# Attention and the first feed-forward put into one block, with the preparation of weights spread over TensorE, GpSimd and ScalarE

## The chip, the cores and the metric

The kernel runs on one core of one Trainium2 chip. The metric is the device time of one execution in microseconds (us). Below, PE is TensorE, DVE is VectorE, ACT is ScalarE, POOL is GpSimd and SP is SyncE, whose queue issues the DMAs.

## The reference

Two layers of a transformer whose normalisations are scaled and shifted by a condition, on x of 4 batches x 512 tokens x 256 features. In what follows a batch is one of these four.

```
x = x + ga * attention0(h)          # 16 heads of 128, causal, alibi
h = layernorm(x) * (1 + cb) + sb
amp = sigmoid(h @ amp_w + amp_b);  ph = tanh(h @ ph_w + ph_b) * pi
h = (cos(ph) + sin(ph)) * amp
for l in range(2):
    e = h @ ent_w[l] + ent_b[l];  ent = e @ ent_pw[l] + ent_pb[l]
    h = layer_norm(h + ent, ln3_g[l], ln3_b[l])
    h = layer_norm(h + sum_p((h @ path_w[l][p] + path_b[l][p]) * mod[l][p]), ln4_g[l], ln4_b[l])
x = x + gb * h
x = x + ga1 * attention1(layernorm(x) * ..)      # one head of 256
x = x + gb1 * ffn1(layernorm(x) * ..)            # weights looked up in a table of 16
```

## The kernel before, in words

Every product of matrices is made of 16-bit parts: each factor is split into a high and a low part ("hi", "lo"), ACT writes the high part, DVE or POOL the low one, and PE makes three products instead of one. The program is a row of blocks. In each block every engine has its own list of instructions, which wait for each other on semaphores; between two blocks all engines meet at a barrier.

- Block 1, attention of layer 0: 64 steps, one for each batch and head, and two closing steps. In step n PE makes the scores of head n, the output product of head n-2 (L1236, "wo") and the context of head n-1 (L1251, from `turned`, which SP's transposing DMAs write). In the closing steps 64 and 65 the context product, `ctx_hi` (ACT, L846), `ctx_lo` (DVE, L1059) and the output product follow each other. DVE also decodes the weights of the last feed-forward, a piece a step (`decode_hot`, `decode_add`, L1014 and L1023); the last four pieces stand in the closing steps, ahead of the reading of the output sums (L1026).
- Block 2, feed-forward of layer 0 and the projections of layer 1. First the preparation: `z(b)` is PE's product of a batch with amp_w and ph_w (24 matmuls of 512 columns), `z_act(b)` its sigmoids and tangents on ACT, `wrap(b)` brings the tangents into the range of the sine (DVE), `sine(b)`, `sine_times(b)`, `sine_hi(b)`, `sine_lo(b)` follow. Beside it four stage weights are made: `stage_w(0)` and `stage_w(2)` are the products ent_w x ent_pw in 32 bits, `weight`, `weight_centre`, `weight_hi`, `weight_lo` take out the mean and split them, and `stage_row(i)`, `bias_row(i)`, `row_mean(i)`, `row_lo(i)` do the same for the four rows of biases. Then 16 units u = 0 to 15: stage u // 4 of batch u % 4. A unit is four tiles of 128 tokens on PE (L1693), each of six products with the stage weight and two products with one row of ones for the bias (`brow_hi`, `brow_lo`); `statistics(u)` on DVE, the inverse root on POOL, `xn_hi` on ACT, `low(u)` on DVE, and two transposing DMAs into `fT` for the next stage. The last stage ends in `gated(u)` and an addition to x.
- Still in block 2, the normalisation `ln2` of layer 1 (class LayerNorm: `normalise`, `modulate`, `inverse`, `split_lo`) and `projections(b)`.
- Block 3 and those behind it: attention and feed-forward of layer 1.

The order of work on each engine is written out by hand. An engine does nothing while the head of its list waits.

## Time and profile before

| | |
|---|---|
| Median of 3 runs | 979.88 us (979.46 to 980.03) |
| The profiled execution's own time | 984.56 us |
| Its span | 982.8 us |
| PE busy, share of the span | 902.3 us, 92% |
| DVE | 754.3 us, 77% |
| ACT | 597.5 us, 61% |
| POOL | 639.7 us, 65% |
| Granted TensorE clock, mean of the span | 0.964 |
| PE busy from 50 to 600 us | 530.34 of 550 us |

Block 1 ends at 616.4 us, block 2 at 808.4 us of the span. "Busy" leaves out waiting. The granted clock is 1.0 where TensorE has its full speed and 0.5 where it has half of it, and a mean over a stretch lies between them.

### The profile page before, as it was taken

The numbers are of one execution on the slowest core, as the hardware profiler recorded it, in microseconds if no ns is written. First come the engines' busy times: TensorE is split into PE (matmuls) and PEld (weight loads), VectorE is DVE, ScalarE is ACT, GpSimd is POOL, SyncE is SP. The second block draws the span as 40 slices with busy tenths as digits, with TensorE's granted clock in tenths as the row PEclk, the third lists the DMA queues.
The fourth block names the chain that finished last, engine by engine and source line by source line (L and its number), as shares of the span: only waits on it lengthen the run. The fifth ranks groups of instructions, "written<-read, shape, count | busy, mean of one in ns | idle before, by whom it ended". The sixth has DMA issues, their size and how long they took to land. (4 is left out here: it accounts for less than half of the span.)

```text
span 982.8 us, 16859 instructions
## 1 busy us (share of the span) xinstructions
PE 902.3 (92%) x5465; PEld 521.8 (53%) x5465; DVE 754.3 (77%) x1827; ACT 597.5 (61%) x1396; POOL 639.7 (65%) x802
## 2 busy tenths in 40 slices
PE   6998999999999999999999995997995888969998
PEld 4654556655565655565555653553553444534555
DVE  6778998898898889988988887554879766774322
ACT  4788778768768876787676872473340345524231
POOL 2668889989899998998898893311522523265321
PEclk9899999999999999999999997898997799989999
DMA  9455556434343444434443463200871004320001
GB/s 334 151 125 140 130 112 143 102 74 81 73 78 67 81 81 76 71 75 77 76 78 63 81 130 91 107 1 1 161 127 40 1 1 76 66 53 0 22 21 43
DMA packets 223562, 81.34 MB, mean 83 GB/s; under 512 B 215620, under 2 KB 215800, under 8 KB 222840
## 3 DMA queue, kind: packets, MB, share of 16 engines
q1 hardware_dynamic: 223480, 80.33, 38.0%
q8 instruction: 41, 0.67, 0.3%
q14 instruction: 41, 0.34, 0.1%
HBM read 25.74 MB, written 2.12 MB: 28 GB/s over the span
## 5 line engine op out<-in xcount | busy, mean ns | idle before, releaser
L767 POOL TENSOR_TENSOR parts<-prob,parts 128x512 f16<-128x512 f32 (+3 forms) x256 | 247.0, 984 | 10.5 <-ACT parts L854 0.3
L761 POOL TENSOR_SCALAR prob<-prob,sinv 128x512 f32<-128x512 f32 (+3 forms) x256 | 154.4, 603 | 67.9 <-DVE sinv L1063 47.8
L863 ACT ACTIVATE prob<-prob,smin 128x512 f32<-128x512 f32 (+3 forms) x256 | 140.5, 550 | 49.0 <-DVE smin L1044 48.8
L854 ACT ACTIVATE parts<-prob 128x512 f16<-128x512 f32 (+3 forms) x256 | 119.9, 468 | 57.6 <-POOL prob L761 49.8
L1044 DVE CUSTOM_DVE_ANT_0 prob<-bank,alibi 128x512 f32<-128x512 f32 (+3 forms) x256 | 110.9, 485 | 18.8 <-PE bank L99 11.8
L1251 PE MATMUL bank<-turned,v_hi 128*128 128x128 f16 (+3 forms) x512 | 105.1, 306 | 9.3 <-DMA turned<-parts 8.6
L99 PE MATMUL bank<-hT_hi,wqk_hi 128*128 128x512 f16 x256 | 98.0, 383 | 0.4 <-DVE hT_lo L535 0.3
L99 PE MATMUL bank<-hT_lo,wqk_hi 128*128 128x512 f16 x256 | 98.0, 383 | 0.0
L99 PE MATMUL bank<-hT_hi,wqk_lo 128*128 128x512 f16 x256 | 98.0, 383 | 0.0
L1014 DVE TENSOR_SCALAR onehot<-idx,entry,lutb 128x1072 f16<-128x1072 f16 x120 | 83.2, 734 | 0.1
L99 PE MATMUL bank<-k_hi,q_hi 128*128 128x512 f16 (+3 forms) x256 | 74.3, 303 | 6.3 <-DVE q_lo L973 6.2
L973 DVE SCALAR_TENSOR_TENSOR q_lo<-bank,bcol,q_hi 128x512 f16<-128x512 f32 x64 | 47.8, 748 | 39.9 <-ACT q_hi L831 39.6
L1236 PE MATMUL bank<-wo_hi,ctx_hi 128*128 128x256 f16 x256 | 70.5, 275 | 8.6 <-DVE ctx_lo L1059 5.6
L1251 PE MATMUL bank<-turned,v_lo 128*128 128x128 f16 (+3 forms) x256 | 78.1, 305 | 0.0
L99 PE MATMUL bank<-k_lo,q_hi 128*128 128x512 f16 (+3 forms) x256 | 77.5, 303 | 0.0
L99 PE MATMUL bank<-k_hi,q_lo 128*128 128x512 f16 (+3 forms) x256 | 74.0, 302 | 0.0
L1236 PE MATMUL bank<-wo_hi,ctx_lo 128*128 128x256 f16 x256 | 70.7, 276 | 0.0
L1236 PE MATMUL bank<-wo_lo,ctx_hi 128*128 128x256 f16 x256 | 70.6, 276 | 0.0
L747 POOL TENSOR_TENSOR alibi<-dist,slopes 128x512 f32<-128x512 f32 x64 | 66.3, 1036 | 0.1
L846 ACT ACTIVATE ctx_hi<-bank,bcol 128x512 f16<-128x512 f32 x64 | 43.4, 679 | 29.8 <-PE bank L1251 29.2
L1251 PEld LDWEIGHTS bank<-turned,v_hi 128*128 128x128 f16 x512 | 46.1, 99 | 27.1 <-DMA turned<-parts 14.8
L2168 POOL TENSOR_TENSOR mT_lo<-prod,mT_hi 128x512 f32 (+3 forms) x24 | 27.6, 1155 | 46.7 <-ACT mT_hi L2189 46.7
(298 smaller groups left out, 2376.9 us busy)
## 6 DMA issues: line engine op xcount, KB each, us to landing
turned<-parts SPq DMA_TRANSPOSE x272, 2.9
stage<-in_wqk SPq DMA_DIRECT2D x8, 512.0 KB, 4.2
...
```

What stands on the lines that cost most here:

```text
L99: ins = pe.matmul(out, a, b, start=(i == 0), stop=(i == len(terms) - 1), **kw)
L747: g.tensor_tensor(alibi[slot][:], dist[:], slopes[:, ds(head, 1)].broadcast_to([P, S]), ALU.mult).then_inc(s_alibi, 1)
L761: g.tensor_scalar(part, part, sinv[:, t:t + 1], PS, ALU.mult, ALU.mult).then_inc(s_norm, 1)
L767: g.tensor_tensor(prob_part(1, t), prob[:, SOFF[t]:SOFF[t] + (t + 1) * P], prob_part(0, t), ALU.subtract).then_inc(s_plo0, 1)
L846: act.activation(ctx_hi[:], ctx_bank[:, :], ACT.Identity, bias=bcol[:, ds(2 * H + out_h, 1)]).then_inc(s_chi, 1)
L854: act.activation(prob_part(0, t), prob[:, SOFF[t]:SOFF[t] + (t + 1) * P], ACT.Copy).then_inc(s_phi0, 1)
L863: act.activation(part, part, ACT.Exp, bias=smin[:, t:t + 1], scale=-1.0, accum_out=ssum[:, t:t + 1]).then_inc(s_exp, 1)
L973: v.scalar_tensor_tensor(q_lo[:], q_bank[:, :], bcol[:, ds(head, 1)], q_hi[:], ALU.add, ALU.subtract).then_inc(s_qlo, 1)
L1014: v.tensor_scalar(out, idx16[:, r * DCHUNK:(r + 1) * DCHUNK], entry[:, ds(m, 1)], lutb[:, 1 + part, ds(m, 1)], ALU.is_equal, ALU.mult).the ...
L1044: v.tensor_tensor_reduce(prob[:, SOFF[t]:SOFF[t] + w], score_out[t], alibi[r % 2][:, S - w:S], 1.0 / (WS * WS), 3e38, ALU.add, ALU.min, sm ...
L1236: ins = pe.matmul(oa[t // 2][:, (t % 2) * D:(t % 2 + 1) * D], ch[:, t * P:(t + 1) * P], wh[:, out_h, :], start=(out_first and t % 2 == 0 a ...
L1251: ins = pe.matmul(ctx_bank[:, j * P:512], vp[:, slot, j, col:col + HD], turned_part(part, j), start=(j == 3 and i == 0), stop=(j == 0 and ...
```

## The change

Blocks 1 and 2 become one block: there is no barrier between them, and each engine goes on as its own waits allow. With that:

- PE makes `stage_w(0)` in pieces within steps 63, 64 and 65, ahead of and behind the output product, and then `z(0)`, `z(1)`, the transposes of the last batch, `z(2)`. `stage_row(2)` and `stage_row(3)` move from in front of unit 0 to in front of unit 2.
- The bias sums ent_b x ent_pw, on PE eight products for each of two rows, are made on POOL (`ent_products`) and only summed over partitions on PE.
- DVE decodes two of the last four pieces in step 64, the third between `wrap(1)` and `wrap(2)`, the fourth behind `wrap(3)`.
- The two bias rows of a stage are joined into one tile of two partitions by a small DMA (`join_row`), so that a tile needs one bias product instead of two.
- The parts of wqkv of layer 1 (`wq1`) are made in six pieces within units 6 to 12 by POOL and ACT; before, ACT and DVE made them behind unit 11 and behind `ln2`.
- The statistics of `ln2` for batches 0 and 1 stand in front of `statistics(15)` on DVE, and ACT does their scaling; `ln2` uses four banks.

```diff
-            self.xq, self.tq, self.banks = xq, tq, banks
+            self.xq, self.tq, self.banks = xq, tq, banks if len(banks) == 4 else 2 * list(banks)
...
-        def normalise(self, v, b0):
+        def statistics(self, v, b0, negative=None):
...
-                combine_stats(v, self.stats, b, (TB + 5) * b + TB, EPS).then_inc(self.vareps, 1)
+                combine_stats(v, self.stats, b, (TB + 5) * b + TB, EPS, negative).then_inc(self.vareps, 1)
+
+        def normalise(self, v, b0):
+            self.statistics(v, b0)
...
+    ln2 = LayerNorm("ln2", xq3, tq3, bank[2:4] + bank[6:8], 1, CA, SA)
...
+    W_OUT = {NSTEP - 1: (0, 5), NSTEP: (7, 13), NSTEP + 1: (15, 18)}
+    W_CTX = {NSTEP - 1: (5, 7), NSTEP: (13, 15)}
...
+            def join_row(i):
+                sp.wait_ge(s_rlo, i + 1)
+                sp.dma_start(brow[1:2, i, :], brow_lo[:, i, :]).then_inc(s_brow[i], 16)
+            join_row(0)
+            join_row(1)
+            sp.wait_ge(s_wlo2, 3 * KT)
+            turn(0)
+            join_row(2)
+            join_row(3)
+            for u in range(1, B):
+                turn(u)
...
+            def ent_products(l, half):
+
+                done = ENT_OPS * l + 3 * half
+                if l or half:
+                    g.wait_ge(s_entsum, done)
+                four = slice(4 * half, 4 * half + 4)
+                bias = cols[:, C_ENTB + l * EC + 4 * half:C_ENTB + l * EC + 4 * half + 4]
+                g.tensor_tensor(ent4, entpw[l][:, four, :], bias.unsqueeze(2).broadcast_to([P, 4, D]), ALU.mult
+                                ).then_inc(s_entsum, 1)
+                g.wait_ge(s_entsum, done + 1)
+                g.tensor_tensor(ent4[:, 0:2, :], ent4[:, 0:2, :], ent4[:, 2:4, :], ALU.add).then_inc(s_entsum, 1)
+                g.wait_ge(s_entsum, done + 2)
+                if half == 0:
+                    g.tensor_tensor(ent_sum[l], ent4[:, 0, :], ent4[:, 1, :], ALU.add).then_inc(s_entsum, 1)
+                else:
+                    for i in range(2):
+                        if i:
+                            g.wait_ge(s_entsum, done + 3)
+                        g.tensor_tensor(ent_sum[l], ent_sum[l], ent4[:, i, :], ALU.add).then_inc(s_entsum, 1)
+            g.wait_ge(s_alo, 2)
+            g.wait_ge(s_ent[0], 64)
+            ent_products(0, 0)
+            ent_products(0, 1)
...
+            ent_products(1, 0)
...
+                if WFIRST <= u < WFIRST + WPIECES:
+                    j = u - WFIRST
+                    g.wait_ge(s_wq1, 32)
+                    g.tensor_scalar(wq1_piece(wq1, j), wq1_piece(wq1, j), -WS if j < 2 else WS, 1.0, ALU.mult, ALU.mult
+                                    ).then_inc(s_wscaled, 1)
+                if WFIRST < u <= WFIRST + WPIECES:
+                    j = u - WFIRST - 1
+                    g.wait_ge(s_whi3, j + 1)
+                    g.tensor_tensor(wq1_piece(wq1_lo, j), wq1_piece(wq1, j), wq1_piece(wq1_hi, j), ALU.subtract
+                                    ).then_inc(s_wlo3, 1)
+                if u == NU - 2:
+                    ln2.inverse(g, 0)
+                    for b_ in range(2):
+                        g.wait_ge(ln2.rstd, b_ + 1)
+                        part = slice(b_ * TB, (b_ + 1) * TB)
+                        g.tensor_tensor(mean[:, part], mean[:, part], rstd[:, part], ALU.mult).then_inc(s_nmr2, 1)
...
+                if n == NSTEP + 1:
+                    weight(1)
+                    weight(3)
+                    act.preload_act_table(ACT.Sigmoid)
...
+            weight(0)
+            z_act(0)
+            weight_hi(1)
+            weight_hi(3)
+            z_act(1)
+            weight_hi(0)
...
+            sine_hi(2)
+            sine(3)
+            weight(2)
+            sine_hi(3)
+            weight_hi(2)
...
+                if u == 0:
+                    bias_row(2)
+                    bias_row(3)
+                if WFIRST <= u < WFIRST + WPIECES:
+                    j = u - WFIRST
+                    act.wait_ge(s_wscaled, j + 1)
+                    act.activation(wq1_piece(wq1_hi, j), wq1_piece(wq1, j), ACT.Copy).then_inc(s_whi3, 1)
...
+            for b in range(2):
+                act.wait_ge(s_nmr2, b + 1)
+                for t in range(TB):
+                    i = b * TB + t
+                    act.activation(xq3[b][:, t, :], x[:, i, :], ACT.Identity, bias=mean[:, i:i + 1],
+                                   scale=rstd[:, i:i + 1]).then_inc(ln2.xn, 1)
...
-                if last:
-                    for r_ in (2 * r, 2 * r + 1):
-                        decode_hot(NSTEP + r_, LUTN - 1, r_)
-                        decode_add(NSTEP + r_, LUTN - 1, 0, r_)
-                        decode_add(NSTEP + r_, LUTN - 1, 1, r_)
+                if n == NSTEP:
+                    decode_last(0)
+                    decode_last(1)
...
+            wrap(0)
+            weight_lo(0)
+            wrap(1)
+            decode_last(2)
+            wrap(2)
+            row_mean(0)
+            row_lo(0)
+            row_mean(1)
+            row_lo(1)
+            sine_times(0)
+            sine_lo(0)
+            sine_times(1)
+            sine_times(2)
+            sine_lo(1)
+            sine_lo(2)
+            wrap(3)
+            decode_last(3)
+            sine_times(3)
+            weight_centre(2)
+            sine_lo(3)
+            weight_lo(2)
+
+            def statistics(u):
...
+                if u == NU - 1:
+                    v.wait_ge(s_xb2, 2)
+                    ln2.free_slots(v)
+                    ln2.statistics(v, 0, mean)
+                statistics(u)
...
+                    if u == 1:
+                        for i in (2, 3):
+                            row_mean(i)
+                            row_lo(i)
...
+            def stage_w(i, first=0, last=2 * (EC + 1)):
+
+                l = i // 2
+                if first == 0 and l == 0:
...
+                if n in W_OUT:
+                    stage_w(0, *W_OUT[n])
...
+                if n in W_CTX:
+                    stage_w(0, *W_CTX[n])
...
-                    terms += [(cols[:, C_ENTB + l * EC + kc:C_ENTB + l * EC + kc + 1], entpw[l][:, kc, :])
-                              for kc in range(EC)]
+                    pe.wait_ge(s_entsum, ENT_OPS * (l + 1))
+                    terms.append((entry[:, 1:2], ent_sum[l]))
...
+            pe.wait_ge(s_alo, 2)
+            pe.wait_ge(s_nlo, piece_done(len(NORMS) - 1, 3))
+            pe.wait_ge(s_masked, 4 * NSTEP)
             z(0)
+            z(1)
             for c in range(KT):
                 for t in range(TB):
                     if c == 0:
                         pe.wait_ge(s_lxn, t + 1)
                     ins = pe.transpose(bank[6 + c][:, t * P:(t + 1) * P], xq1[:, t, c * P:(c + 1) * P], ident[:, :])
                 ins.then_inc(s_lturn, 1)
-            stage_w(0)
-            z(1)
             z(2)
             stage_row(0)
             stage_row(1)
             z(3)
             stage_w(2)
-            stage_row(2)
-            stage_row(3)
 
             for u in range(NU):
                 st, b = stage_of(u)
+                if u == 2:
+                    stage_row(2)
+                    stage_row(3)
                 if st == 0:
                     pe.wait_ge(s_hlo, b + 1)
                     pe.wait_ge(s_hlo1, b + 1)
                     if b == 0:
                         pe.wait_ge(s_wlo2, weight_done(0))
...
-                    terms += [(ones16[:, :], br[:, st, :]) for br in (brow_hi, brow_lo)]
+                    terms.append((ones16[:, :], brow[:, st, :]))
```

The rest of the diff moves block 2's lists as they are behind those of block 1 and gives tiles new places.

In the order of PE, closing steps: the pieces of `stage_w(0)` (entpw, entwT) stand around the output product of step 63 (wo). Before:

```order
L99 MATMUL bank<-k_hi,q_lo 128x256
L1236 MATMUL bank<-wo_hi,ctx_hi 128x256 [waits ctx_lo_done]
L1236 MATMUL bank<-wo_lo,ctx_hi 128x256
L1236 MATMUL bank<-wo_hi,ctx_lo 128x256
L1236 MATMUL bank<-wo_hi,ctx_hi 128x256
```

And in the change:

```order
L99 MATMUL bank<-k_hi,q_lo 128x256
L1778 MATMUL bank<-entpw_127,entwT_126 128x256 [waits v_lo_done,ent0_in]
L1778 MATMUL bank<-entpw_127,entwT_126 128x256 x4
L1853 MATMUL bank<-wo_hi,ctx_hi 128x256 [waits ctx_lo_done]
L1853 MATMUL bank<-wo_lo,ctx_hi 128x256
```

Five of the eighteen products now stand between the scores of the last head and the output product, with a wait of their own for the loads of entwT and entpw (ent0_in).

In the order of DVE, between the second `wrap` (wrapped, tanh) and the products with the sine (sigm). Before:

```order
L1770 TENSOR_SCALAR wrapped<-tanh 128x1024 [waits wrapped,z_act]
L1772 SCALAR_TENSOR_TENSOR tanh<-wrapped,tanh 128x2x512 [waits wrapped]
L1758 TENSOR_SCALAR rmean<-rsum 1x1 [waits bias_row_copied]
L1762 SCALAR_TENSOR_TENSOR brow_lo<-wrow,brow_hi 1x256 [waits bias_row_hi]
L1758 TENSOR_SCALAR rmean<-rsum 1x1 [waits bias_row_copied]
L1762 SCALAR_TENSOR_TENSOR brow_lo<-wrow,brow_hi 1x256 [waits bias_row_hi]
L1778 SCALAR_TENSOR_TENSOR sigm<-tanh,sigm 128x512 [waits sine]
```

And in the change:

```order
L1583 SCALAR_TENSOR_TENSOR tanh<-wrapped,tanh 128x2x512 [waits wrapped]
L1419 TENSOR_SCALAR onehot<-idx_121,entry,lutb 128x1072 [waits decoded]
L1419 TENSOR_SCALAR onehot<-idx_121,entry,lutb 128x1072
L1428 TENSOR_TENSOR wdec_hi<-wdec_hi,onehot 128x1072 [waits decoded]
L1428 TENSOR_TENSOR wdec_lo<-wdec_lo,onehot 128x1072 [waits decoded]
L1581 TENSOR_SCALAR wrapped<-tanh 128x1024 [waits wrapped,z_act]
L1583 SCALAR_TENSOR_TENSOR tanh<-wrapped,tanh 128x2x512 [waits wrapped]
L1569 TENSOR_SCALAR rmean<-rsum 1x1 [waits bias_row_copied]
L1573 SCALAR_TENSOR_TENSOR brow_lo<-wrow,brow 1x256 [waits bias_row_hi]
```

A decoding piece stands in front of the third `wrap`, and so in front of the means of the bias rows, for which ACT waits.

## Rows read from the trace of the kernel before

**Rows 1.** Busy time by stretch: start:end, length, PE, PEld, DVE, ACT, POOL, clock, DMA share, GB/s.
```profile
600.00:620.00 20.00, 10.74 (x44) 5.04 (x45) 15.49 (x38) 4.04 (x11) 2.00 (x4) 0.62 0.24 53
621.30:646.00 24.70, 24.70 (x120) 14.52 (x119) 14.88 (x26) 11.52 (x23) 7.31 (x9) 0.98 0.19 77
740.00:760.00 20.00, 10.06 (x66) 5.77 (x65) 19.51 (x65) 0.00 (x0) 5.30 (x5) 0.79 0.10 29
```

**Rows 2.** PE in order of time: start, length, instruction, count, idle time before it.
```profile
593.96 0.28 PE L1236 MATMUL bank<-wo_hi,ctx_hi 128*128 128x256 f16 x1 [2.13 <-DVE ctx_lo L1059]
609.25 0.40 PE L1236 MATMUL bank<-wo_hi,ctx_hi 128*128 128x256 f16 x1 [1.56 <-DVE ctx_lo L1059]
616.67 0.58 PE L99 MATMUL bank<-hT_hi,amph_hi 128*128 128x512 f16 x1 [4.68 <-PEq L639]
621.75 0.54 PE L99 MATMUL bank<-hT_hi,amph_hi 128*128 128x512 f16 x1
```

**Rows 3.** DVE in order of time, end of block 1 and start of block 2.
```profile
611.54 1.03 DVE L1014 TENSOR_SCALAR onehot<-idx,entry,lutb 128x1072 f16<-128x1072 f16 x2
613.87 1.28 DVE L1026 SCALAR_TENSOR_TENSOR osum<-bank,gate 128x512 f32<-128x512 f32 x2
619.94 1.38 DVE L1737 TENSOR_SCALAR xq<-x,mean,rstd 128x256 f32<-128x256 f32 x4 [0.77 <-POOL rstd L1445]
```

**Rows 4.** The last load of entpw: its issue on SP, and the tile's times to landing.
```profile
588.24 0.43 SPq L708 DMA_DIRECT2D entpw<-in_entpw  x1
DMA to landing us min/median/max: 5.0/5.2/8.7
```

**Rows 5.** PE in order of time, stage weight 0 and bias row 2.
```profile
625.37 3.62 PE L1619 MATMUL bank<-entpw,entwT 128*128 128x256 f32 x16
668.64 5.89 PE L1644 MATMUL bank<-entpw,cols 128*1 128x256 f32 x16 [4.43 <-DVE wst L1745]
```

**Rows 6.** Tiles tanh and sigm: ns min/median/max of an instruction, first and last start.
```profile
L1778 DVE SCALAR_TENSOR_TENSOR sigm<-tanh,sigm x8: 671/682/1645, 654.4 to 681.3; 128x512 f32<-128x512 f32 x8
L1772 DVE SCALAR_TENSOR_TENSOR tanh<-wrapped,tanh x4: 1224/1226/1226, 635.3 to 666.6; 128x1024 f32<-128x1024 f32 x4
L1460 POOL TENSOR_TENSOR hT_lo<-sigm,hT_hi x4: 1153/1230/1577, 656.0 to 682.1; 128x512 f16<-128x512 f32 x4
```

**Rows 7.** DVE and ACT in order of time, from the bias rows to unit 0.
```profile
647.85 0.14 DVE L1758 TENSOR_SCALAR rmean<-rsum 1x1 f32<-1x1 f32 x1 [1.89 <-ACT wrow L1515]
653.33 2.00 ACT L1523 ACTIVATE tanh<-tanh 128x1024 f32<-128x1024 f32 x2
669.17 1.04 ACT L1523 ACTIVATE tanh<-tanh 128x1024 f32<-128x1024 f32 x1
680.66 1.27 DVE L1778 SCALAR_TENSOR_TENSOR sigm<-tanh,sigm 128x512 f32<-128x512 f32 x2
683.69 1.41 DVE L1830 BATCH_NORM_STATS2 stats<-bank 128x6 f32<-128x256 f32 x4
686.69 1.57 ACT L1570 ACTIVATE xn_hi<-bank,rstd 128x256 f16<-128x256 f32 x4 [4.10 <-POOL rstd L1467]
```

**Rows 8.** PE's unit products: one group of line 1693, and two neighbours of one tile.
```profile
L1693 PE MATMUL bank<-wst_hi,fT_hi x96: 272/278/283, 695.8 to 747.0; 128*128 128x256 f16 x96
679.31 0.28 PE L1693 MATMUL bank<-brow_hi,ones 1*128 1x256 f16 x1
679.43 0.27 PE L1693 MATMUL bank<-brow_lo,ones 1*128 1x256 f16 x1
```

**Rows 9.** DVE and PE in order of time, from the last stage to the projections.
```profile
740.45 1.66 DVE L1852 SCALAR_TENSOR_TENSOR xnq<-bank,rstd,gg 128x256 f32<-128x256 f32 x4
752.87 1.40 DVE L278 BATCH_NORM_STATS2 stats<-x 128x6 f32<-128x256 f32 x4
756.98 2.84 DVE L286 TENSOR_SCALAR xq<-x,mean,rstd 128x256 f32<-128x256 f32 x8
766.25 0.61 PE L99 MATMUL bank<-hT_hi,wq_hi 128*128 128x512 f16 x1 [3.68 <-DVE wq_lo L1881]
```

969 lines of the change are left out of this document (466 added, 503 removed).

## The prediction

> **What bounds the kernel now.** I read the page first, then the busy times by stretch, then the order of time of PE and DVE where PE's share falls. The page says PE 92% of the span, and the steps of block 1 cannot be shortened by a change behind them, so the question is where PE is not full. It is at the seams: from 600 to 620 us PE is busy for 10.7 of 20 us at a mean clock of 0.62, and from 740 to 760 us for 10.1 of 20 us while DVE has 19.5 of 20 [rows 1]. From 621.3 to 646 us PE is full [rows 1], but with work that the change moves elsewhere. Up to step 63 the lists of all engines are the same before and after, and so are those behind the last projections; what is to be timed is the stretch from 592 to 766 us. A time "after" below is written on the clock of this one execution (its own time 984.56 us, span 982.8 us; the median of the runs is 979.88 us, so a difference is taken from the first and then subtracted from the median).
>
> **Part A, the closing steps.** PE waits 2.13 us ahead of the output product at 593.96, and 1.56 us ahead of the one at 609.25 [rows 2]. Stage weight 0 is two groups of 3.62 us and two small products, some 7.3 us [rows 5], now laid into such gaps. But the first piece waits for the last load of entpw, issued at 588.24, 5.2 us to landing [rows 4]: 593.4. Its five products take 5/16 of 7.2 us, 2.2 us, so the output product starts at 595.6, 1.6 us late; with PE kept at full clock behind it about 0.7 us of that remains, since the next transposes wait for the context product. The context of the last head ends on columns that ran at half the clock, which saves about 1.3 us; output product at 609.25 + 0.65 - 1.3 = 608.6, twelve products at full clock 1.3 us: 609.9. Before, the reading of the output sums started at 613.87, held up by the decoding piece in front of it [rows 3], now moved. Gain: 613.87 - 609.9, say 3.9 us. If PE falls to half its clock there, the pieces cost twice, and some 3 us of it go.
>
> **Part B, DVE's list up to the bias rows.** From that reading to the end of `xq` is 619.94 + 1.38 - 613.87 = 7.4 us [rows 3], less 0.3 us of barrier: 617.0. POOL's first products (from 600.7 on) lie beside it. PE starts z(0) at 609.9 instead of 616.67, needs no stage weight between, and runs it at full clock instead of half until 621.75 [rows 2]; it is then ahead of what DVE gives it, so DVE's list sets the pace: 14.9 us of the same instructions as before in 621.3 to 646 [rows 1], one decoding piece of 613.87 - 611.54 = 2.3 us [rows 3], and 0.7 us of waiting for ACT: the mean of bias row 0 at 635.0. From there to the first sine took 653.33 - 647.85 = 5.5 us [rows 7]; about 1 us of it was waiting for PE's second row, now ready: 639.5.
> POOL makes its bias sums and gates beside these wraps. What that costs is not shown here and is bounded: alone the second half of a wrap (`tanh`) takes 1226 ns, while beside POOL's `hT_lo` the product `sigm` goes from 682 up to 1645 ns [rows 6]. No slowing gives 0; eight such instructions slowed by that 0.96 us give 8 us. I take 4 us, near the middle, as POOL has gaps (it waits for two loads and for `hT_hi`): first sine at 643.5, 9.8 us earlier.
> The Trainium skill ("SBUF — State Buffer", Who interferes with whom) says that a DVE instruction with two SBUF inputs and a GpSimd instruction reading SBUF exclude each other for their whole length; the 1645 ns above agree. By it alone the upper end of the bound would be the likelier one, and the sum 4 us smaller.
>
> **Part C, from the first sine to unit 0's statistics.** Before: 683.69 - 653.33 = 30.4 us [rows 7]. In it the last sine was done at 669.17 + 1.04 = 670.2, but DVE's products with it came at 680.66, because the means of bias rows 2 and 3 stood in front, waiting for PE (5.89 us of 1-column products at half the clock, after a wait of 4.43 us [rows 5]). Those rows now stand behind: 10.5 us go. The decoding piece ahead of `sine_times(3)` (2.3 us, of which 1 us lies beside the sine) gives back 1.4 us. So 21.3 us: statistics(0) at 664.8, 18.9 us earlier.
>
> **Part D, the rows behind unit 0.** Before, unit 4 started 695.8 - 683.69 = 12.1 us later [rows 7, 8]. Now unit 2 waits for rows 2 and 3, row 3 for `bias_row(2)` on ACT, that for `xn_hi(0)`, and that for statistics(0): 686.69 + 1.57 - 683.69 = 4.6 us to the end of `xn_hi(0)` [rows 7]; then a small copy, PE's row at half clock and a second copy, an estimate of 3.1 us (bounds: 0, and 10.5 us, the whole of what both rows held up before). Unit 2 at +7.7 us. Two units of 3.9 us follow, and PE comes from idleness: after such it ran 5.1 us at half clock (616.67 to 621.75 [rows 2]), which costs 2.7 us. Unit 4 at +18.3 us: 6.2 us are lost. Unit 4 starts 12.7 us earlier.
>
> **Part E, the rate.** Units 4 to 15 took 1.08 us a tile (696 to 747 us, 48 tiles), 4.32 us a unit; two neighbouring bias products start 0.12 us apart [rows 8]. One less in four tiles and ten units (4 to 13) is 4.8 us. I take 4.0, since the transposes of a unit need the units before and the loads of `wq1` come between. Its lower bound is 0, if DVE or the DMAs set the rate; its upper 4.8. The six pieces of `wq1` on POOL and ACT lie in their gaps. The last two units are DVE's.
>
> **Part F, ln2.** From the end of `gated` at 752.87 to the first projection at 766.25 are 13.4 us [rows 9]. Statistics (756.98 - 752.87 = 4.1 us) now stand ahead of unit 15's, so they still take DVE's time; scaling (2.8 us) goes to ACT beside them, and the wait for `wq_lo` (3.68 us) goes. What is left behind `gated` is two modulations, one ACT copy and two low parts on POOL at 1.2 us each [rows 6], the first beside the second modulation: an estimate of 4.2 us (bounds: 2.4 us, the low parts alone, and 13.4 - 4.1 - 2.8 = 6.5 us, all that stands there now), with the 4.1 us in front 8.3: 5.1 us gained.
>
> **Sum.** 12.7 (A to D) + 4.0 + 5.1 = 21.8 us. 984.56 - 21.8 = 962.8 profiled; 979.88 - 21.8 = 958.1 us in the median.
>
> **Rivals.**
> R1, light contention: POOL hardly slows DVE, and PE holds its clock at unit 2. For it: POOL had 7.3 us of work in 24.7 [rows 1] and DVE's `tanh` kept to 1224 to 1226 ns [rows 6]. Against: the change adds twelve products of up to 1024 columns on POOL to that stretch or just ahead of it. It gives 4 + 2.7 more: 979.88 - 28.5 = 951.4.
> R2, the rate doesn't follow and the wraps pay in full: the units stay at 4.32 us because the way through statistics, POOL, ACT and transpose sets them, and contention costs 8 us. For it: DVE's unit work and these steps are near the unit's length; against: before, PE was what was waited for. 21.8 - 4.0 - 4 = 13.8: 966.1.
> R3, slower than before: with the new gaps PE stays at half clock in the units. A unit then takes 7.8 instead of 3.9 us, and from the sixth such unit on (21.8 / 3.9 = 5.6) the kernel is slower; over twelve units 46.8 us, 979.88 - 21.8 + 46.8 = 1004.9. For it: half clock behind each idle stretch [rows 2], and PE idles again ahead of unit 2. Against: it came back after 5.1 us each time PE had work in a row.
> R4, no gain: the barrier was the wait's name and not its cause, and a chain that I don't see (a small DMA of `join_row` in front of unit 0, the loads of `wq1` in front of POOL's roots) ends at the same time. The gains of C would have to vanish whole; the rows give nothing for it: about 978.
>
> **Chances.** Forecast 958.1 (its own range 954 to 962): 48%. R1 951.4: 20%. R2 966.1: 24%. R3 4%. R4 4%, half of it within 0.2%. The range 949 to 968 us holds the forecast, R2 and most of R1. 0.2% is 2 us, about what runs of this kernel can tell from no change. Faster by more: 0.94 (forecast, R1, R2 and half of R4); within: 0.02; slower: 0.04.
>
> **What would show it.** In the profile after: no wait of PE or DVE for a barrier near 616 us; PE's first L1778 product at 593.4 with a DMA as releaser (A); the wraps' `tanh` on DVE above 1.23 us while POOL works, and the first sine at 643.5 (B; below 641 for R1, above 646 for R2); the sines and statistics(0) 21 us apart (C); PE idle ahead of the row products and 18 us from statistics(0) to the first `fT` product (D); 0.96 us a tile at a clock of 1.0 (E; 1.08 for R2); first projection some 8 us behind the end of `gated` less the 4 us in front (F). The prediction is wrong if the first `fT` product comes later than 688 us or the units run at half clock.

## The result, and the profile after

The changed kernel is faster, by about a third of what was forecast. The ratio of its runs to those of the kernel before is 0.9923 (95% interval 0.9900 to 0.9947), which is 7.5 us (5.2 to 9.8) on a median before of 979.67 us, so about 972 us; forecast were 958.1 us, with a range of 949 to 968. (Two of the four executions of the changed kernel, 994.46 and 998.81 us at a mean clock of 0.939 and 0.934 where the other two, 971.66 and 972.08, had 0.960 and 0.964, are left out of the ratio, as such long ones are in every ratio below; with them the median of the four is 983.27 us.)

Two profiles of each kernel were taken in the end: before 982.8 us of span (the one that the prediction was made from) and 976.4; after 969.9 and 967.7. The table cuts them at the same instructions. The places are starts: the read-out is the first `osum` on DVE for the last batch; the sine the first `tanh<-tanh` on ACT; statistics(0) the first reading of unit 0's bank; `fT` the first product of unit 4; gated the first `xnq` (unit 12); the low part the first `qk_lo` of the projections; the minimum the first `smin` of the next attention.

| stretch, us | before, 1st | before, 2nd | after, 1st | after, 2nd | gain 1st | gain 2nd | forecast |
|---|---|---|---|---|---|---|---|
| start to read-out (A) | 613.9 | 610.4 | 613.4 | 611.4 | 0.4 | -1.0 | 3.9 |
| read-out to sine (B) | 39.5 | 39.5 | 38.1 | 38.1 | 1.4 | 1.4 | 5.9 |
| sine to statistics(0) (C) | 30.4 | 30.5 | 22.1 | 22.1 | 8.2 | 8.4 | 9.1 |
| statistics(0) to `fT` (D) | 12.1 | 12.1 | 17.7 | 17.7 | -5.6 | -5.6 | -6.2 |
| `fT` to gated (E) | 44.6 | 44.5 | 41.5 | 41.8 | 3.1 | 2.7 | 4.0 |
| gated to low part (F) | 29.4 | 29.4 | 24.6 | 24.6 | 4.8 | 4.8 | 5.1 |
| low part to minimum | 40.5 | 37.3 | 40.1 | 39.9 | 0.3 | -2.6 | 0 |
| minimum to the end | 172.5 | 172.7 | 172.3 | 172.1 | 0.3 | 0.6 | 0 |
| sum | 982.8 | 976.4 | 969.9 | 967.7 | 12.9 | 8.7 | 21.8 |

C to F came as worked out, each within 1.3 us, and both times. A and B did not: 9.8 us were forecast and 0.3 to 1.8 are there. The stretch from the low part to the minimum, where nothing was forecast, takes 37.2 to 38.3 us in some of the profiles of this document and 39.9 to 40.5 in the others. Both profiles of the changed kernel have the long one, and which part of that is the change's doing is not shown.

The busy times by stretch of the profile after (columns: stretch, its length, then busy time and count of PE, PEld, DVE, ACT, POOL, then PE's granted clock, DMA share, GB/s):

```profile
600.00:620.00 20.00, 16.07 (x84) 9.50 (x83) 17.44 (x30) 6.63 (x16) 11.34 (x10) 0.91 0.64 165
620.00:640.00 20.00, 17.46 (x83) 7.47 (x82) 19.13 (x27) 8.58 (x18) 13.43 (x11) 1.00 0.00 1
640.00:660.00 20.00, 12.15 (x57) 8.96 (x56) 14.55 (x19) 10.98 (x17) 8.49 (x8) 0.76 0.00 0
660.00:680.00 20.00, 14.82 (x53) 5.41 (x50) 15.40 (x34) 10.08 (x22) 6.59 (x8) 0.50 0.02 5
700.00:720.00 20.00, 18.72 (x136) 11.36 (x136) 16.45 (x54) 7.09 (x19) 12.89 (x18) 1.00 0.94 183
740.00:760.00 20.00, 10.68 (x32) 5.23 (x33) 13.93 (x42) 7.94 (x14) 11.90 (x11) 0.57 0.00 1
```

Against [rows 1] the seam at 600 to 620 us is as wished: PE 16.1 us of 20 at a clock of 0.91, where it had 10.7 at 0.62. But DVE, busy 15.5 us of that stretch before, is now busy for 17.4 and then for 19.1 us of 20, and POOL, which had 2.0 us of work there, has 11.3 and 13.4. It is DVE's list that shows what happened (order of time on DVE in the profile after; start, duration, and in brackets the wait ahead with what ended it):

```profile
600.18 3.46 DVE L1419 TENSOR_SCALAR onehot<-idx,entry,lutb 128x1072 f16<-128x1072 f16 x2
604.73 2.40 DVE L1428 TENSOR_TENSOR wdec_lo<-wdec_lo,onehot 128x1072 f16<-128x1072 f16 x1
607.16 2.26 DVE L1419 TENSOR_SCALAR onehot<-idx,entry,lutb 128x1072 f16<-128x1072 f16 x2
611.13 0.74 DVE L1469 SCALAR_TENSOR_TENSOR ctx_lo<-bank,bcol,ctx_hi 128x512 f16<-128x512 f32 x1
613.45 1.29 DVE L1431 SCALAR_TENSOR_TENSOR osum<-bank,gate 128x512 f32<-128x512 f32 x2 [1.58 <-PE bank L1853]
...
619.25 4.45 DVE L1548 TENSOR_SCALAR xq<-x,mean,rstd 128x256 f32<-128x256 f32 x4 [0.77 <-POOL rstd L1039]
...
631.03 2.38 DVE L1581 TENSOR_SCALAR wrapped<-tanh 128x1024 f32<-128x1024 f32 x1
633.45 2.17 DVE L1583 SCALAR_TENSOR_TENSOR tanh<-wrapped,tanh 128x1024 f32<-128x1024 f32 x1
635.54 1.81 DVE L1564 SCALAR_TENSOR_TENSOR wst_lo<-wst,wst_hi 128x256 f16<-128x256 f32 x2
...
646.94 0.13 DVE L1569 TENSOR_SCALAR rmean<-rsum 1x1 f32<-1x1 f32 x1
```

And what POOL did beside it (order of time on POOL, same profile):

```profile
600.04 1.89 POOL L1021 TENSOR_TENSOR amph<-entpw,cols 128x1024 f32<-128x1024 f32 x1
604.31 2.25 POOL L1021 TENSOR_TENSOR amph<-entpw,cols 128x1024 f32<-128x1024 f32 x1
...
619.19 1.89 POOL L1021 TENSOR_TENSOR amph<-entpw,cols 128x1024 f32<-128x1024 f32 x1
621.16 1.26 POOL L1024 TENSOR_TENSOR amph<-amph 128x512 f32<-128x512 f32 x1
...
630.52 2.34 POOL L1021 TENSOR_TENSOR amph<-entpw,cols 128x1024 f32<-128x1024 f32 x1
...
637.03 4.58 POOL L1048 TENSOR_TENSOR gg<-gate,rows 128x256 f32<-128x256 f32 x4
```

The four `xq` took 1.38 us before [rows 3] and take 4.45 now. They start 0.06 us behind a POOL product of 1.89 us (619.19), two more of POOL follow at once (1.26 us at 621.16 and a last one to 623.2), and the fourth `xq` ends at 623.7. The low part of the last context waits for nothing that the profile names: it stands in DVE's list behind two decoding pieces that beside POOL take 10.9 us (600.18 to 611.13; 4.8 us in `sums_pe` below), and with that it starts 1.7 us behind the end of `ctx_hi` (609.48). That is 1.7 of the 2.7 us by which the last output product is late, at 611.92 against 609.25 [rows 2].

### The profile page after: what moved, and what is told of

It is laid out like the page before. It is cut to its first block and busy times, and to the rows that moved or that the text cites. A ratio compares the mean times of both kernels' runs of the same rounds, so it can differ in the third digit from the quotient of the medians.

```text
span 969.9 us, 16713 instructions
## 1 busy us (share of the span) xinstructions
PE 890.8 (92%) x5373; PEld 518.5 (53%) x5373; DVE 763.9 (79%) x1817; ACT 601.5 (62%) x1408; POOL 669.2 (69%) x830
## 3 DMA queue, kind: packets, MB, share of 16 engines
q1 hardware_dynamic: 223608, 80.33, 38.5%
## 5 line engine op out<-in xcount | busy, mean ns | idle before, releaser
L968 POOL TENSOR_TENSOR parts<-prob,parts 128x512 f16<-128x512 f32 (+3 forms) x256 | 247.3, 985 | 10.5 <-ACT parts L1152 0.3
L1454 DVE CUSTOM_DVE_ANT_0 prob<-bank,alibi 128x512 f32<-128x512 f32 (+3 forms) x256 | 111.0, 486 | 16.5 <-PE bank L99 11.0
L1419 DVE TENSOR_SCALAR onehot<-idx,entry,lutb 128x1072 f16<-128x1072 f16 x120 | 87.8, 773 | 0.0
```

Of the source, the lines that this page charges most:

```text
L968: g.tensor_tensor(prob_part(1, t), prob[:, SOFF[t]:SOFF[t] + (t + 1) * P], prob_part(0, t), ALU.subtract).then_inc(s_plo0, 1)
L1419: v.tensor_scalar(out, idx16[:, r * DCHUNK:(r + 1) * DCHUNK], entry[:, ds(m, 1)], lutb[:, 1 + part, ds(m, 1)], ALU.is_equal, ALU.mult).the ...
L1454: v.tensor_tensor_reduce(prob[:, SOFF[t]:SOFF[t] + w], score_out[t], alibi[r % 2][:, S - w:S], 1.0 / (WS * WS), 3e38, ALU.add, ALU.min, sm ...
```

## The experiments

Twelve runs follow: a second profile of each kernel, and ten variants, each beside the kernel before on the same chip. The chips differ a little (their medians before are 978.8 to 980.1 us), so the last column of this table, and the gains told below, are the ratio on a common 980 us. A difference between two variants carries the intervals of both, some 2 to 4 us together.

| kernel | ratio to before (95%) | median of all its executions, us | on 980 us |
|---|---|---|---|
| changed kernel | 0.9923 (0.9900 to 0.9947) | 983.3 | 972.5 |
| before_again, after_again | one execution each | 978.1 and 969.5 | |
| no_sums | 0.9797 (0.9766 to 0.9828) | 976.9 | 960.1 |
| sums_pe | 0.9801 (0.9773 to 0.9829) | 960.0 | 960.5 |
| eight | 0.9982 (0.9946 to 1.0018) | 980.5 | 978.2 |
| gates_late | 0.9761 (0.9746 to 0.9775) | 957.2 | 956.6 |
| rows_first | 0.9847 (0.9831 to 0.9863) | 966.4 | 965.0 |
| w_whole | 0.9856 (0.9833 to 0.9879) | 966.1 | 965.9 |
| best1 | 0.9697 (0.9671 to 0.9722) | 951.0 | 950.3 |
| before_sums | 1.0108 (1.0073 to 1.0143) | 987.7 | 990.6 |
| fill | 0.9752 (0.9728 to 0.9775) | 954.7 | 955.7 |
| ln2_late | 0.9730 (0.9702 to 0.9757) | 954.4 | 953.5 |

And their profiles, cut as above:

| stretch, us | no_sums | sums_pe | eight | gates_late | rows_first | w_whole | best1 | before_sums | fill | ln2_late |
|---|---|---|---|---|---|---|---|---|---|---|
| start to read-out | 608.2 | 611.4 | 612.3 | 609.6 | 611.2 | 607.4 | 609.6 | 609.7 | 610.0 | 614.6 |
| read-out to sine | 31.5 | 31.6 | 38.1 | 27.9 | 31.6 | 38.5 | 26.0 | 42.4 | 26.0 | 26.0 |
| sine to statistics(0) | 22.1 | 22.1 | 22.1 | 22.1 | 34.1 | 22.1 | 18.5 | 28.4 | 18.5 | 18.5 |
| statistics(0) to `fT` | 18.6 | 17.7 | 23.7 | 16.5 | 10.4 | 17.7 | 16.9 | 13.3 | 16.9 | 17.0 |
| `fT` to gated | 41.5 | 41.4 | 44.5 | 41.7 | 42.1 | 41.3 | 41.2 | 44.5 | 43.3 | 41.4 |
| gated to low part | 24.6 | 24.6 | 24.6 | 24.6 | 24.6 | 24.6 | 24.6 | 29.4 | 24.6 | 28.6 |
| low part to minimum | 37.6 | 37.6 | 38.3 | 40.1 | 39.9 | 37.4 | 37.6 | 37.2 | 40.0 | 37.3 |

### A second profile of each kernel

Both kernels unchanged, one profile each.

> The kernel before, unchanged, for a second profile. Its first profiled execution took 984.56 us, 4.7 us more than the median of its runs (979.9), while the profiled execution of the changed kernel (971.66) lies on its own runs. If the 4.7 us are a stretch at half clock that comes and goes (theory), this profile shows 978 to 980 us and one seam between 592 and 810 us that is 4 to 5 us shorter than in the first. If they are there in every profile of this kernel (rival), it shows 984 again with the same stretches.

> The changed kernel, unchanged, for a second profile. If the slowing by POOL's products is what the first profile showed and no accident of one execution, xq takes 4.4 us again, the wrap 0 4.5 us, and the read-out to the first sine 38 us. If they were an accident, 33 to 35 us.

The second profile of before took 978.13 us (span 976.4), and not one seam but two are shorter than in the first: the closing steps by 3.5 us and the projections by 3.2. The clock names them. First profile of before, three stretches of 5 us, and the same of the second:

```profile
595.00:600.00 5.00, 3.75 (x17) 1.85 (x15) 3.08 (x5) 2.45 (x5) 4.58 (x6) 0.68 0.14 27
605.00:610.00 5.00, 3.17 (x10) 1.31 (x11) 1.86 (x4) 0.69 (x1) 0.00 (x0) 0.50 0.00 0
790.00:795.00 5.00, 5.00 (x19) 1.94 (x18) 3.30 (x6) 1.37 (x2) 1.49 (x2) 0.73 0.02 3
```

```profile
595.00:600.00 5.00, 2.28 (x12) 1.24 (x11) 3.04 (x5) 1.30 (x3) 3.49 (x6) 0.83 0.48 93
605.00:610.00 5.00, 1.48 (x12) 1.09 (x12) 4.89 (x9) 0.00 (x0) 0.00 (x0) 1.00 0.00 0
790.00:795.00 5.00, 5.00 (x36) 3.29 (x34) 2.67 (x5) 2.51 (x4) 0.00 (x0) 1.00 0.00 0
```

In the first, PE's clock is at 0.50 from 605 to 610 and below full at 790 to 795, where it is full in the second. So the prediction was made from an execution that ran at half clock (1.2 instead of 2.4 GHz) in places where the next one did not, and part A counted on winning back half clock that the next execution never had. Two things limit this: from 595 to 600 us both executions ran below full clock (0.68 and 0.83), and in `before_again` DVE, busy for 4.89 of 5 us at 605 to 610, is at the decoding pieces, which end at 610.46 and hold up the read-out at 610.38. The slowing of DVE, in contrast, is there in both profiles of the changed kernel, instruction for instruction: in the second `xq` takes 4.45 us, the first wrap 2.38 and 2.17, and read-out to sine is 38.1 us both times.

### Without POOL's sums, and with them on PE

`no_sums` leaves the bias sums out: two small fills write zero in their place, and the bias rows lack that part. `sums_pe` computes all, with the sums on PE as before the change:

```
-            ent_products(0, 0)
-            ent_products(0, 1)
 ...
-                    pe.wait_ge(s_entsum, ENT_OPS * (l + 1))
-                    terms.append((entry[:, 1:2], ent_sum[l]))
+                    terms += [(cols[:, C_ENTB + l * EC + kc:C_ENTB + l * EC + kc + 1], entpw[l][:, kc, :])
+                              for kc in range(EC)]
```

> The changed kernel without POOL's products for the bias sums: the two rows of sums are set to zero by two small fills, so the bias rows lack that part. Theory 1 (POOL's products slow DVE's instructions beside them): the decoding pieces ahead of the last context go back to 2.3 us each and the output product from 611.9 to about 609, xq from 4.45 to 1.4 us, the first wrap from 4.6 to about 2 us; first sine 6 to 8 us earlier, 972 - 7 = 965 us. Theory 2 (DVE's list is late because PE ran at half clock from 606 to 609 us and the transposes of the last probabilities came late; POOL only fills gaps): first sine at most 1 us earlier, 971 to 972 us.

> The changed kernel with the bias sums where they were before, as eight one-column products of PE in each of rows 0 and 2. Theory 1: the gain of leaving them out on POOL, some 7 us, less what PE pays: row 0 is hidden, since PE is done with its list 8 us before unit 0 starts; row 2 stands in front of unit 2 at half clock, eight products of some 0.47 us, 3.7 us. 972 - 7 + 3.7 = 968.7 us. Theory 2: nothing is gained and row 2 is paid, 975.7 us.

Both come out at 960 us, 12 us below the changed kernel, and that is more than theory 1 had allowed. Read-out to sine is 6.5 us shorter in both, and that is POOL's. Of the read-out, 0 to 5 us earlier by the pair of profiles that is compared, 1.7 us are POOL's: in the changed kernel `ctx_lo` starts 1.7 us behind the end of `ctx_hi` in both profiles, in these two within 0.04 us. The rest of the profiles' difference is mostly the stretch from the low part to the minimum (37.6 against 40.1 and 39.9 us), which differs as much between the two profiles of before. Theory 2 is out, since PE ran at half clock in the closing steps of `sums_pe` too (a clock of 0.66 at 605 to 610 us, the same as in the changed kernel) and read-out to sine is short all the same. PE's price is nothing: the row products of row 0 lie in PE's slack, and those of row 2 end at 670.4 us, when DVE is still at unit 0's low parts (669.45 to 671.1), which stand ahead of the row's mean; statistics(0) to `fT` is 17.7 us with and without them. The instructions themselves, first `onehot` and `wdec_lo` from 597 to 613 us in the changed kernel, then the same in `sums_pe` (minimum, median and maximum in ns):

```profile
L1419 DVE TENSOR_SCALAR onehot<-idx,entry,lutb x4: 955/1440/2042, 600.2 to 608.5; 128x1072 f16<-128x1072 f16 x4
L1428 DVE TENSOR_TENSOR wdec_lo<-wdec_lo,onehot x3: 704/1671/2402, 595.3 to 610.5; 128x1072 f16<-128x1072 f16 x3
```

```profile
L1415 DVE TENSOR_SCALAR onehot<-idx,entry,lutb x4: 551/554/559, 599.6 to 602.5; 128x1072 f16<-128x1072 f16 x4
L1424 DVE TENSOR_TENSOR wdec_lo<-wdec_lo,onehot x2: 709/710/710, 601.3 to 603.7; 128x1072 f16<-128x1072 f16 x2
```

The same code, 554 ns at the median without POOL beside it and 1440 with it.

### One part of the change alone, on the kernel before

The bias sums on POOL in the kernel before, behind the root of the last batch, and nothing else.

> The kernel before with one part of the change alone: the bias sums as POOL's products instead of eight one-column products of PE in rows 0 and 2. In the kernel before, DVE is busy for only 22.9 of the 40 us from 620 to 660, while PE is full until 646. Theory: the slowing of DVE (8 us of it in the changed kernel) costs only where DVE's list is the path; here it lies in DVE's waits, and PE is relieved of 3.6 us in row 0 and about 4 us at half clock in row 2: 979.7 - 5 = 975 us. Rival: POOL's products slow DVE by the same 6 to 8 us wherever they stand, and the kernel gets slower, 983 to 986 us.

The theory of the slack falls: with this part alone the kernel is 1.1% slower (10.6 us by the ratio, 7.2 to 14.0). The rival has the direction, but its range of 983 to 986 us and its 6 to 8 us of slowing are not what came (990.6 us, and 2.9 us in the stretch concerned). I had read "DVE busy for 22.9 of 40 us" as room. It isn't all room, since DVE's waits come first (4.13 us up to 629.34) and its instructions stand together behind them (order of time on DVE, before_sums):

```profile
615.80 4.46 DVE L1765 TENSOR_SCALAR xq<-x,mean,rstd 128x256 f32<-128x256 f32 x4 [0.77 <-POOL rstd L1449]
...
632.86 2.17 DVE L1800 SCALAR_TENSOR_TENSOR tanh<-wrapped,tanh 128x1024 f32<-128x1024 f32 x1
634.96 5.25 DVE L1781 SCALAR_TENSOR_TENSOR wst_lo<-path,gcols,wst_hi 128x256 f16<-128x256 f32 x4
```

Four `wst_lo` take 5.25 us that take 1.66 in the changed kernel, where POOL was idle beside them. Read-out to sine grows by 2.9 us although PE has row 0's eight products (3.61 us in the trace of `best1`) less to do in it. From the sine to statistics(0) it is 2.0 us shorter, from there to `fT` 1.2 longer, so the three stretches together lose only 2.1 us. Its profiled execution was the shortest of its six (981.9; the others 983 to 994), so this trace shows only 3 to 4 us of the 10; where the rest lies is open.

### POOL's gates out of the way

In `sums_pe` POOL still makes its gates beside the first two wraps. `gates_late` puts them into the units:

```
-            for b in range(B):
-                g.tensor_tensor(gg[:, b, :], gate[:, b * D:(b + 1) * D], g4, ALU.mult).then_inc(s_gg, 1)
 ...
+                if 2 <= u < 2 + 2 * B:
+                    bb = (u - 2) // 2
+                    if u % 2 == 0:
+                        g.tensor_tensor(gg[:, bb, :], gb_, g4, ALU.mult).then_inc(s_gg, 1)
```

> Base is the changed kernel with the bias sums on PE (960.0 us). Only POOL's products for the gates move: from beside the first two wraps into the units 2 to 8, with the additions to x two units later. Theory 1 (whatever POOL reads from SBUF beside DVE's two-operand and SBUF-to-SBUF instructions slows these): wrap 0 goes from 2.84 to 1.91 us, weight_lo 0 from 1.81 to 0.87, wrap 1 from 2.84 to 1.91, the one-hot from 1.84 to 1.02; first sine 3.6 us earlier after statistics of the last batch, 956.4 us; xn_lo in the units stays at 1.65 us, since it reads PSUM. Rival (that slowing lies in DVE's slack, since the sigmoids and tangents of the next batch come no sooner): less than 1 us, 959.5 us.

960.5 to 956.6 us, and read-out to sine from 31.6 to 27.9 us: 3.7, as worked out from the durations. The wraps are the witness. Their first half (`wrapped<-tanh`), in turn in the changed kernel, in `sums_pe` and in `gates_late`:

```profile
L1581 DVE TENSOR_SCALAR wrapped<-tanh x4: 679/1210/2380, 631.0 to 665.2; 128x1024 f32<-128x1024 f32 x4
```

```profile
L1577 DVE TENSOR_SCALAR wrapped<-tanh x4: 682/950/1212, 626.1 to 656.7; 128x1024 f32<-128x1024 f32 x4
```

```profile
L1578 DVE TENSOR_SCALAR wrapped<-tanh x4: 680/683/687, 624.2 to 651.0; 128x1024 f32<-128x1024 f32 x4
```

With POOL silent all four take the 683 ns of the fastest. In the units the same products do not lengthen `xn_lo`, which reads PSUM. The small steps of the statistics, which read SBUF, do take longer beside POOL's products (`half_var` 0.64 us at 676.95 where it takes 0.17 alone), but `fT` to gated is 41.7 us against 41.4 (DVE, then POOL, both from `gates_late`; the low parts take 1.66 us with a gate product from 682.35 beside them, as everywhere):

```profile
681.20 1.66 DVE L1650 SCALAR_TENSOR_TENSOR xn_lo<-bank,rstd,xn_hi 128x256 f16<-128x256 f32 x4
...
682.35 0.72 POOL L1059 TENSOR_TENSOR gg<-gate,rows 128x256 f32<-128x256 f32 x1
```

### Parts C and D undone

Base `sums_pe`; `stage_row(2)` and `(3)` with their work on ACT and DVE in front of unit 0 again.

> Same base (960.0 us). Bias rows 2 and 3 go back in front of unit 0 on PE, ACT and DVE, as before the change. By parts C and D of the prediction statistics(0) comes 9.1 us later behind the first sine (22.1 to some 31), and unit 4 then 5.6 to 6.2 us sooner behind it (17.7 to about 12): 960 + 3 = 963 us. Rival: the wait moved with the rows and nothing was won, so undoing it costs nothing, 960 us. Second rival: the rows in front keep PE at full clock for the first units, and it is faster, 957 us.

4.5 us slower (960.5 to 965.0), in the forecast direction and a little more. The variant also puts stage weight 2 ahead of the rows on ACT and DVE, as before the change. The two terms are both larger than I had them: the sine to statistics(0) takes 34.1 us, 12.0 more, and statistics(0) to `fT` 10.4, 7.3 less. Their difference of 4.7 us is the measured one, and the trade C for D is confirmed as a gain. Both rivals (960 and 957 us) are out.

### Part A's pieces undone

Base `sums_pe`; stage weight 0 as one block behind the first z, and on ACT its sums behind `z_act(0)`:

```
-    W_OUT = {NSTEP - 1: (0, 5), NSTEP: (7, 13), NSTEP + 1: (15, 18)}
-    W_CTX = {NSTEP - 1: (5, 7), NSTEP: (13, 15)}
+    W_OUT, W_CTX = {}, {}
 ...
             z(0)
+            stage_w(0)
             z(1)
```

> Same base (960.0 us). Stage weight 0 (7.3 us of PE) is one block again behind the first z, none of it in the closing steps. By part A of the prediction the pieces lie in PE's gaps and put the read-out some 0.7 us late; taken out, the read-out comes up to 0.7 us earlier, and if the same 7.3 us are hidden behind DVE's list (PE is done with its own 0.5 us ahead of unit 0, but the statistics wait for DVE, not for PE), the kernel takes 960 to 961 us: part A's pieces bring nothing by themselves. Rival: PE sets the pace of the z products and row products then, the first sine is 4 to 7 us later, 964 to 967 us.

The rival has the time right, 5.4 us slower, though the first sine comes 2.9 us later and not 4 to 7. With the pieces read-out to sine is 6.9 us shorter (31.6 against 38.5), and without them DVE waits for just that (order of time on DVE, `w_whole`), first for ACT's copy of stage weight 0, then for PE's transposes of the last batch:

```profile
621.08 0.17 DVE L1548 TENSOR_SCALAR wmean<-wsum 128x2 f32<-128x2 f32 x1 [4.61 <-ACT wst L1129]
...
625.76 1.53 DVE L1601 TENSOR_SCALAR tq<-bank,modT 128x512 f32<-128x512 f32 x2 [2.29 <-PE bank L1916]
```

What the pieces cost the read-out is not well shown: it comes at 607.4 without them and at 608.2 to 614.6 in the seven profiles that have them and not POOL's sums, and part of such differences is there before the pieces start. Counted from the start of `ctx_hi` ahead of the output product of step 63, it comes 20.2 us later without them and 20.3 to 23.1 with them. Part A was worked out as a gain at the read-out; the gain of the pieces is behind it.

### Part E undone

The changed kernel with two products for the bias row, `(ones16[0:1, :], brow[0:1, ...])` and `(ones16[0:1, :], brow_lo[...])`.

> The changed kernel with the bias rows' high and low part as two products with one row each, eight products per tile as before; the small DMAs that join the rows are still there. If PE sets the rate of the units and the join gave part E its 3.1 us (10 units of 4 tiles at 0.08 us), it takes 972 + 3 = 975 us and a tile takes 1.08 us again. If the rate came from something else (the order of statistics, the pieces of wq1), it stays at 972 us.

`fT` to gated goes back to 44.5 us from 41.5, the 3.0 us of the forecast. The kernel loses 5.7 us (972.5 to 978.2, with some 4 us of uncertainty), and the profile has the rest between statistics(0) and `fT`, 23.7 instead of 17.7 us: PE stays at half clock there until past 690 us (clock 0.50 from 680 to 690 and 0.76 from 690 to 700, against 0.78 and 1.00 in the changed kernel). That the second product keeps the clock down is not shown; one profile can't tell it from the changes of clock between executions.

### Part F undone

Base `best1` (below); ln2's statistics behind the last gated product, and POOL's roots after unit 15's.

> Base is the best version (951.0 us). Only the order of ln2 is undone: its statistics stand behind the last gated product again, and so do POOL's inverse roots and the scaling on ACT that wait for them. By part F of the prediction DVE's 4.1 us only change sides, and what was hidden beside them comes back: a root on POOL (1.0 us), its product with the mean, ACT's scaling (2.8 us), some 5 us: 956 us, and the stretch from the first gated product to the first low part of a projection goes from 24.6 to about 29.5 us. Rival: the half clock of the first projections set that stretch, and it stays within 1.5 us of 24.6, 951 to 952.5 us.

Gated to low part grows by 4.0 us to 28.6, and the kernel by 3.2 (950.3 to 953.5; the intervals overlap by 2 us, the stretch does not). That is less than the 5 us of the forecast, and the rival of the half clock is out, since the stretch moved by more than its 1.5 us. The scaling on ACT that now stands alone, and DVE waiting behind it (ACT, then DVE):

```profile
735.40 4.05 ACT L1278 ACTIVATE xq<-x,mean,rstd 128x256 f32<-128x256 f32 x8 [22.00 <-POOL mean L1081]
...
738.05 1.66 DVE L298 TENSOR_SCALAR tq<-bank,modT 128x512 f32<-128x512 f32 x2 [3.94 <-PE bank L337]
```

### A version that beats both

`best1` is `gates_late` with DVE's list put in order for its waits: the decoding pieces stand where DVE had waited for ACT.

```
             wrap(1)
-            decode_last(2)
             wrap(2)
 ...
             row_lo(1)
+            decode_last(2)
 ...
             sine_lo(1)
-            sine_lo(2)
+            decode_last(3)
             wrap(3)
-            decode_last(3)
+            sine_lo(2)
             sine_times(3)
```

> Same base, the gates in the units as in gates_late, and on DVE decoding piece 2 behind the bias rows' low parts (where DVE waited 2 us for the first sine), piece 3 ahead of the last wrap and the last wrap ahead of the low part of batch 2 (where DVE waited 4.1 us for it). If DVE's list is the path up to statistics(0): 3.6 us of the gates, 2.3 + 0.8 us of piece 2, 2.3 us of piece 3 and up to 2.5 us of the last wrap, less what ACT and PE then hold up, 960 - 9 = 951 us (949 to 955). Rival: ACT's chain of sines and tables sets it, and only the gates' part shows, 956 us.

950.3 us, 3.0% below the kernel before and 2.3% below the changed one. 9 us below `sums_pe` were forecast and 10.2 came: 5.6 from read-out to sine (31.6 to 26.0; in it 1.9 for piece 2, not 3.1, since ACT now waits 3.37 us for PE's row 0, up to 630.12), 3.6 from the sine to statistics(0).

### Keeping PE busy for its clock

Base `best1`; thirty products of 128x512 without use while PE waits for ln2.

> Base is the best version so far (951.0 us). PE gets 30 products of 128x512 without use (6.5 us at full clock, into a bank that nobody reads) in the 7.6 us in which it waits for ln2, between its last unit and the transposes. Theory: the first projections ran at half clock because PE had stood idle ahead of them (726 to 736.7 us); kept busy, the transposes take 1.5 instead of 2.7 us and the nine products at half clock 1.9 us less: 2 to 3 us gained, 948.5 us. Rival: the way through ACT, DVE and POOL (modulation, high and low part) sets the start of the projections, and the clock falls again in the gaps between: less than 1 us, 950.5 us.

The rival's mechanism is right, nothing is gained at the projections, but the kernel is also 5.4 us slower, which neither had. Order of time on PE in `fill`, and the stretches around it:

```profile
721.26 6.65 PE L1962 MATMUL bank<-hT_hi,wst_hi 128*128 128x512 f16 x30
728.91 0.73 PE L337 MATMUL bank<-ident,xq 128*128 128x128 f32 x2 [1.00 <-ACT xq L1278]
735.81 0.59 PE L99 MATMUL bank<-hT_hi,wq_hi 128*128 128x512 f16 x1 [1.24 <-POOL hT_lo L319]
```

```profile
725.00:730.00 5.00, 3.73 (x17) 1.53 (x15) 4.86 (x21) 1.84 (x4) 3.24 (x5) 1.00 0.00 0
730.00:735.00 5.00, 2.86 (x14) 2.08 (x13) 4.47 (x9) 3.86 (x8) 1.71 (x2) 0.60 0.00 2
735.00:740.00 5.00, 4.19 (x10) 1.50 (x11) 1.76 (x3) 1.55 (x3) 5.00 (x4) 0.50 0.02 3
```

The clock is full through the fill and in the first transposes, and half again from 731 us on; ahead of that PE had waited 1.00 us, and waits of 1.55 and 1.24 us follow; the first projections run at half clock as without the fill, gated to low part is 24.6 us in both. The time is lost elsewhere (2.1 us from `fT` to gated and 2.4 from the low part to the minimum, at clocks of 0.96 and 0.93 where `best1` has 1.00 in both, and 2.6 from the minimum to the end). Why the clock dips there, ahead of the added products too, this run doesn't tell.

## Why the prediction was wrong, step by step

**The step that failed** is the cost of POOL's new products beside DVE, in two places of the working. Part A has no such cost at all; the one sentence on the products in the closing steps, in part B ("POOL's first products (from 600.7 on) lie beside it"), treats them as free. They lie beside two decoding pieces on DVE, which go from 4.8 to 10.9 us, and the low part of the last context waits behind those for 1.7 us. In part B the cost is there with 4 us, out of bounds of 0 and 8. Read-out to sine was to take 33.6 us with these 4, so 29.6 without; it takes 38.1, that is 4.5 more than forecast, 8.5 more than without slowing, and above the upper bound. Taken away on the chip, the sums give 31.5 or 31.6 and sums and gates together 27.9, so POOL costs 10.2 us there, and the rest of part B's working was 1.7 us too long. 3.1 us of the 10.2 are the four `xq`, which part B timed as before. The bound was eight instructions at 0.96 us [rows 6]. But more than eight lie there (four `xq`, two low parts of stage weight 0, two instructions in each of three wraps, four of a decoding piece), and single ones lose more (`wrapped` from 680 to 2380 ns). It was worked out from one pair of instructions, and should have been from POOL's busy time: the sums and gates are 19.1 us of POOL between 619 and 646 us, and over half of them came on top of DVE's list. Rival R2 had named this ("contention costs 8 us"), but its other half was wrong: the rate did follow. Its 966.1 us lie as far from the 972 measured as R4's 978, whose mechanism is not there at all.

R1 rested on a misread row. That `tanh` kept to 1224 to 1226 ns [rows 6] says nothing of contention, because POOL stood idle beside all four wraps; on POOL the kernel before has nothing between 631.0 and 656.0 us, where three of the wraps lie, and the fourth starts at 665.92, behind POOL's product of 1.15 us from 664.29:

```profile
656.02 1.31 POOL L1460 TENSOR_TENSOR hT_lo<-sigm,hT_hi 128x512 f16<-128x512 f32 x1 [24.99 <-ACT hT_hi L1529]
```

The Trainium skill ("SBUF — State Buffer", Who interferes with whom) was cited with the rule of the exclusive lock, for the upper end. The trace now agrees with it beyond the case that I took it for: `xq` and `wrapped` have only one tensor as SBUF input (beside it `xq` has one mean and one root per partition), and they go from 345 to 1112 ns apiece and from 683 to 2380. They are `tensor_scalar`, for which the Trainium skill names in the same section the second way into the lock, the 2-port mode. Both of its rules together cover `xq`, the wraps and the one-hots of the list; what these lose, 10.2 us, is known from the runs alone.

**The second step** is part A's clock, and the baseline with it. Part A took 1.3 us of half clock off the last context and had named the risk ("If PE falls to half its clock there"). It came: in the changed kernel the clock is 0.66 at 605 to 610 us. Counted from the start of that `ctx_hi` (590.72 before), the read-out was to come 19.2 us later and came 23.6 us later in both profiles. `sums_pe`, with the same clock there, has 21.9, so 1.7 us are POOL's; `gates_late`, at full clock, has 20.6, so some 1.3 us are the half clock; the other 1.4 us are open. The second profile of before has 21.6 where the first has 23.2, with the decoding pieces still in front of the read-out. A difference of two stretches that is only clock is no gain. The execution that the prediction was made from lies 4.7 us above the median of its runs, which is most of what the first pair of profiles (12.9 us) shows beyond the runs (7.5 us).

**Points that held.** No barrier wait near 616 us. The first `L1778` product waits for `entpw` by DMA, at 592.53 (593.4 forecast):

```profile
592.53 2.42 PE L1778 MATMUL bank<-entpw,entwT 128*128 128x256 f32 x10 [1.53 <-DMA entpw<-in_entpw]
...
611.92 0.28 PE L1853 MATMUL bank<-wo_hi,ctx_hi 128*128 128x256 f16 x1 [1.75 <-DVE ctx_lo L1469]
...
656.04 0.37 PE L1961 MATMUL bank<-wst_hi,hT_hi 128*128 128x256 f16 x1 [7.85 <-DVE hT_lo L1594]
...
691.40 0.28 PE L1961 MATMUL bank<-wst_hi,fT_hi 128*128 128x256 f16 x1
...
753.97 0.59 PE L99 MATMUL bank<-hT_hi,wq_hi 128*128 128x512 f16 x1 [1.24 <-POOL hT_lo L319]
```

C: 22.1 us for 21.3. D: 17.7 us for 18.3, in part by luck: PE idles 7.9 us ahead of unit 0 and runs units 0 and 1 and the rows at half clock, so unit 2 starts 9.4 us behind statistics(0) and not 7.7, but the clock is full again 1.4 us into unit 2, and units 2 and 3 take 8.4 us and not 10.5. (The working's 2.7 for half of 5.1 us here, and its 1.4 for 2.3 less 1 in part C, are 0.1 us too large, which changes nothing.) E: a tile takes 0.97 us (0.96 forecast), the gain is 3.1 or 2.7 us (4.0). What is missing fits one wait of PE of 1.28 us ahead of unit 8, which the kernel before does not have:

```profile
708.29 0.28 PE L1961 MATMUL bank<-wst_hi,fT_hi 128*128 128x256 f16 x1 [1.28 <-DMA fT_lo<-xn_lo]
```

F: the last gated product ends at 749.99, the first projection starts at 753.97, 4.0 us behind it (4.2 forecast). The first `fT` product comes at 691.40, later than the 688 that was named as the sign of a wrong prediction, and all of that is A and B: 651.54 instead of 643.5 at the first sine. With POOL's sums taken back (`sums_pe`) the kernel takes 960.5 us, 2.4 from the forecast; that is nearer than the working deserves, since the gates still cost 3.7 us there and its profile has 2.9 us less than the first of before in the stretch from the low part to the minimum, where 0 was forecast.

R1 (light contention) is out by the 10.2 us, and R4 by part C, whose gain came whole. R3, a loss by half clock in the units, was not what decided the comparison, but what was said against it (full clock "came back after 5.1 us each time") rested on one row and did not hold: in the changed kernel PE was busy without a wait from 656.04 to 669.7, units 0 and 1, at a clock of 0.50 to the end. Nor is R3 without a trace elsewhere, for `eight` shows a piece of its mechanism, 5.9 us more in units 2 and 3 together.
